# Rotary halves of queries and keys swapped by SBUF transfers instead of a product on TensorE

### Which function is being tuned?

```python
def rotate_half(x):
    x1, x2 = jnp.split(x, 2, axis=-1)
    return jnp.concatenate([-x2, x1], axis=-1)
...
    q = q * cos * scale + rotate_half(q) * sin * scale
    k = k * cos / scale + rotate_half(k) * sin / scale
...
def _layer(x, wqkv, qs, ksc, wo, lg, lb, w1, b1, w2, b2):
    h = shift_token(x)
    qkv = h @ wqkv
    q, k, v = jnp.split(qkv, 3, axis=-1)          # 8 heads of 64
    q = l2norm(q) * qs
    k = l2norm(k) * ksc
    q, k = rotary_xpos(q, k)
    o = local_attention(q, k, v)                  # windows of 128 look at themselves and the one before
    x = x + o @ wo
    ...                                           # then the MLP
```

### Which lines change?

The scaled copy `xe` is now written before the squares. SyncE then copies its four groups of 32 partitions crosswise into a new buffer `xs`, by four transfers of 64 KB within SBUF for q and four for k in each window; the semaphore of the rotation product is replaced by one for q and one for k that the transfers raise. VectorE multiplies `xs` instead of the PSUM buffer, and the signs are in the sine tables. The two products with `rot64`, its load and the PSUM buffer `p_ro` are gone. TensorE's projections wait for the squares as well, since these now come second. The loads that SyncE issued at the start of the stage are issued after the transfers of the first window.

```diff
-        p_ss, p_ro = s.ps("p_ss"), s.ps("p_ro")
+        p_ss = s.ps("p_ss")
...
             @block.sync
             def _(sp):
-                fetch(sp, s_ahead, ahead)
+                def swapped(i, x):
+                    sp.wait_ge(s_x1, upto(i, 2, x + 1))
+                    sp.wait_ge(s_rt, max(0, upto(i - 1, 2, x + 1)))
+                    for b in range(4):
+                        to = 32 * (b ^ 1)
+                        sp.dma_start(xs[to:to + 32, x, :], xe[32 * b:32 * b + 32, x, :]).then_inc(s_ro[x], 16)
+
+                for i in range(n_win):
+                    for x in range(2):
+                        swapped(i, x)
+                    if i == 0:
+                        fetch(sp, s_ahead, ahead)
                 fetched(sp, s_ahead, ahead)
...
                 def project_q(i):
                     pe.wait_ge(s_gx, i + 1)
                     pe.wait_ge(s_x1, 2 * i)
+                    pe.wait_ge(s_sq, 2 * i)
...
                 def project_k(i):
                     pe.wait_ge(s_x1, 2 * i + 1)
+                    pe.wait_ge(s_sq, 2 * i + 1)
...
-                def turn(i, x):
-                    pe.wait_ge(s_x1, upto(i, 2, x + 1))
-                    pe.wait_ge(s_rt, upto(i, 2, x))
-                    pe.matmul(p_ro[:, :], g["rot64"][:, :], xe[:, x, :], start=True, stop=True).then_inc(s_ro, 1)
...
                         squares(n, 1)
-                        turn(n, 0)
                     if attend:
                         values(i, 0)
                         transposes(i, 2)
-                    if more:
-                        turn(n, 1)
...
                 def scaled(i, x):
+                    act.wait_ge(s_pq if x == 0 else s_pk, i + 1)
                     act.wait_ge(s_ad, 2 * i)
-                    act.wait_ge(s_ro, 2 * i)
+                    act.wait_ge(s_ro[x], 64 * i)
                     act.activation(xe[:, x, :], (p_q, p_k)[x][:, :], ACT.Copy, scale=gam[:, x:x + 1]).then_inc(s_x1, 1)
...
                     if more:
+                        scaled(n, 0)
                         square(n, 0)
-                        scaled(n, 0)
...
                 def rotated(i, x):
-                    dve.wait_ge(s_ro, upto(i, 2, x + 1))
+                    dve.wait_ge(s_ro[x], 64 * (i + 1))
                     dve.wait_ge(s_qe if x == 0 else s_ke, i)
                     t_ = tab[:, 2 * x + 1:2 * x + 2, WIN + off(i):2 * WIN + off(i)].to_broadcast([P, HM, WIN])
-                    dve.tensor_tensor(halves(tb[:, x]), halves(p_ro[:, :]), t_, ALU.mult).then_inc(s_rt, 1)
+                    dve.tensor_tensor(halves(tb[:, x]), halves(xs[:, x]), t_, ALU.mult).then_inc(s_rt, 1)
...
     tab = np.stack([np.concatenate([x.T, x.T], 0) for x in tabs], 1).astype(np.float32)
+    tab[:, 1::2] *= np.where(i % 64 < 32, -1.0, 1.0).astype(np.float32)[:, None, None]
```

More of the change, by code:

```diff
@@ L1355, in window_stage @@
         p_s = [s.ps(f"p_s{e}") for e in range(2)]
-        names = "ini gx pq pk pv qe ke ve sc mx ex rs pr tr tea teb o oe wo out ss ro sq x1 n rn a rt ad ahead".split()
+        names = "ini gx pq pk pv qe ke ve sc mx ex rs pr tr tea teb o oe wo out ss roq rok sq x1 n rn a rt ad ahead".split()
         (s_ini, s_gx, s_pq, s_pk, s_pv, s_qe, s_ke, s_ve, s_sc, s_mx, s_ex, s_rs, s_pr, s_tr, s_tea, s_teb,
-         s_o, s_oe, s_wo, s_out, s_ss, s_ro, s_sq, s_x1, s_n, s_rn, s_a, s_rt, s_ad,
+         s_o, s_oe, s_wo, s_out, s_ss, s_roq, s_rok, s_sq, s_x1, s_n, s_rn, s_a, s_rt, s_ad,
          s_ahead) = (s.sem(x) for x in names)
-        s_te = (s_tea, s_teb)
+        s_te, s_ro = (s_tea, s_teb), (s_roq, s_rok)
         YL, Z = g["YL"], g["Z"]
-        sq, xe, n2, ta, tb = (s.sb(n, [P, 2, 512]) for n in ("sq", "xe", "n2", "ta", "tb"))
-        p_ss, p_ro = s.ps("p_ss"), s.ps("p_ro")
+        sq, xe, xs, n2, ta, tb = (s.sb(n, [P, 2, 512]) for n in ("sq", "xe", "xs", "n2", "ta", "tb"))
+        p_ss = s.ps("p_ss")
         p_k, p_w = p_q, p_v
@@ L1564, in _ @@
                 squares(0, 0)
-                turn(0, 0)
                 project_k(0)
                 squares(0, 1)
-                turn(0, 1)
                 project_v(0)
@@ L1625, in body @@
                     if more:
+                        scaled(n, 1)
                         square(n, 1)
-                        scaled(n, 1)
                     if attend:
@@ L1640, in _ @@
                 for x in range(2):
+                    scaled(0, x)
                     square(0, x)
-                    scaled(0, x)
                 roots(0)
@@ L2299, in build @@
         g["part_dram"] = nc.dram_tensor("part_dram", [3, P, 4, T], BF16, kind="Internal").ap()
-        g["late_loads"] = loads([(n, [P, P], d[n]) for n in ("ident", "blk64", "rot64")])
+        g["late_loads"] = loads([(n, [P, P], d[n]) for n in ("ident", "blk64")])
         masks = loads([(n, [P, P], d[n], BF16) for n in ("idb", "mkq")] + [("mqk", [P, 512], d["mqk"])])
@@ L2352, in constants @@
     c["blk64"] = (i[:, None] // 64 == i[None, :] // 64).astype(np.float32)
[L2354 to L2357, removed]
     c["idb"] = bf(np.eye(P))
```

### Where does the old version spend its time?

One profiled execution on the slowest core, in us unless ns is written; L12 is line 12 of the kernel. 1 busy time (PEld: TensorE's weight loads), 2 busy tenths in 40 slices (PEclk: granted clock), 3 DMA queues, 4 the chain that ended last, 5 costly groups with the idle time before them and its releaser, 6 DMA issues. The chain is left out here.

```text
span 917.6 us, 12107 instructions; the slowest of 8 cores (911.5 to 917.6 us)
## 1 busy us (share of the span) xinstructions
PE 743.5 (81%) x4160; PEld 457.6 (50%) x4160; DVE 445.2 (49%) x1127; ACT 389.7 (42%) x849; POOL 104.1 (11%) x139
## 2 busy tenths in 40 slices
PE   5866999989659888779878375799976978999497
PEld 2412343433138777655444133466654754666386
DVE  3749778821435455640482633366642214466322
ACT  2510656666533334211332322666743317566331
POOL 1060000010000000000000001423210023232000
PEclk9965899999988998879999697999998979799887
DMA  8460920000400000010000532300000000000000
GB/s 219 165 140 15 178 76 13 8 10 11 138 1 1 1 2 1 1 48 0 1 1 0 170 106 78 117 1 2 1 1 0 1 1 0 1 1 2 1 0 24
DMA packets 25068, 35.24 MB, mean 38 GB/s; under 512 B 5304, under 2 KB 16056, under 8 KB 24880
## 3 DMA queue, kind: packets, MB, share of 16 engines
q1 hardware_dynamic: 25008, 34.47, 14.0%
HBM read 28.18 MB, written 3.70 MB: 35 GB/s over the span
## 5 line engine op out<-in xcount | busy, mean ns | idle before, releaser
L815 ACT ACTIVATE ca_pt<-ca_p_s 128x512 f32<-128x512 f32 (+3 forms) x192 | 79.7, 497 | 76.6 <-PE ca_p_s L689 65.3
L652 PE MATMUL ca_p<-ca_ks,ca_qs 96*128 96x512 bf16 (+3 forms) x152 | 51.3, 363 | 21.0 <-PEq L96 11.1
L833 DVE CUSTOM_DVE_ANT_0 g_Y<-ca_p,g_mqk 128x256 f32<-128x256 f32 (+3 forms) x98 | 45.6, 491 | 23.3 <-PE ca_p L652 13.9
L686 PE MATMUL ca_p_s<-ca_qs,ca_ks 99*128 99x512 bf16 (+3 forms) x192 | 51.4, 336 | 2.4 <-DMA ca_qs<-ca_mt 2.1
L1606 ACT ACTIVATE lo_pr<-lo_p_s,lo_nm 128x256 f32<-128x256 f32 (+1 forms) x80 | 35.9, 459 | 36.4 <-DVE lo_nm L1674 36.2
L652 PEld LDWEIGHTS ca_p<-ca_ks,ca_qs 96*128 96x128 bf16 x152 | 14.5, 101 | 62.9 <-DVE ca_mp L833 22.1
L698 PE MATMUL ca_p_o<-ca_pt,ca_vg 128*32 128x512 f32 (+3 forms) x384 | 41.7, 506 | 0.2
L1674 DVE TENSOR_REDUCE lo_nm<-lo_p_s 128x2 f32<-128x512 f32 (+1 forms) x40 | 24.7, 658 | 32.4 <-PE lo_p_s L1487 32.4
L1441 PE MATMUL lo_p_q<-lo_gx,g_lo_wq 128*128 128x128 f32 x176 | 28.8, 332 | 13.9 <-POOL lo_gx L1417 13.9
L836 DVE TENSOR_REDUCE ca_mp<-ca_p 128x1 f32<-128x512 f32 x54 | 35.2, 681 | 6.2 <-PE ca_p L652 5.8
L1423 POOL TENSOR_TENSOR lo_ta<-lo_xe,g_tab 128x512 f32<-128x512 f32 x22 | 27.9, 1269 | 76.2 <-ACT lo_xe L1587 74.9
(11 more groups left out here) (355 smaller groups left out, 1661.9 us busy)
## 6 DMA issues: line engine op xcount, KB each, us to landing
g_ml_w<-in_mlp_w_dram SPq DMA_DIRECT2D x2, 1536.0 KB, 14.6
ca_qs<-part_dram SPq DMA_DIRECT2D x18, 128.0 KB, 5.3
ca_ks<-part_dram SPq DMA_DIRECT2D x18, 128.0 KB, 7.3
g_wmod<-in_wmod_dram SPq DMA_DIRECT2D x1, 1536.0 KB, 12.9
part_dram<-sp_part SPq DMA_DIRECT2D x6, 256.0 KB, 2.9
part_dram<-g_part SPq DMA_DIRECT2D x6, 256.0 KB, 3.0
g_tab<-in_tab_dram SPq DMA_DIRECT2D x1, 1536.0 KB, 11.0
g_ml_w<-in_mlp_w_dram SPq DMA_DIRECT2D x2, 768.0 KB, 15.0
```

Of the source, the lines that this page charges most:

```text
L652: pe.matmul(bank[:, 0:c1 - c0], qs[r][0:R0, j, t * P:(t + 1) * P], ks[r][0:R0, j, c0:c1], start=True, stop=True).then_inc(s_s1, 1)
L686: ins = pe.matmul(p_s[j][:, c0:512], ks[u][0:R0 + 3, j, kt * P:(kt + 1) * P], qs[u][0:R0 + 3, j, n * 512 + c0:(n + 1) * 512], start=True, ...
L815: act.activation(pt[:, st % 2, j, c0:512], p_s[j][:, c0:512], ACT.Exp).then_inc(s_ex, 1)
L833: ins = dve.tensor_tensor_reduce(kept[:, n % 2, 0:c1 - c0], bank[:, 0:c1 - c0], mqk[:, 512 - (c1 - c0):512], 1.0, -3.0e38, ALU.add, ALU.ma ...
```

### What were the times without the change?

| | before |
|---|---|
| time, median of 3 runs | 923.79 us (920.93 to 923.82) |
| profiled execution, its own time | 919.66 us |
| its span, slowest of 8 cores | 917.6 us (others from 911.5) |
| PE busy | 743.5 us, 81% |
| DVE busy | 445.2 us, 49% |
| ACT busy | 389.7 us, 42% |
| GpSimd (POOL) busy | 104.1 us, 11% |
| L1464 PE, sums of squares | 44 matmuls, mean 651 ns |
| L1427 POOL, sum of the two products | 22, mean 1308 ns |
| L1423 POOL, cosine product | 22, mean 1269 ns |

### Did it help?

Change in run time: +1.4%.

The changed kernel took 935.75 us (median; 934.18 to 938.39) against 922.91 us: a ratio of 1.0145, 95% interval 1.0114 to 1.0176. That is 13 us slower, above the range of 920.0 to 932.0 us. Executions in which the cores of a die show a lower granted clock and run some per cent longer are left out of every time and ratio here. The profiled execution of the changed kernel was the slowest of its four (938.39 us).

The account below looks back on a forecast made before the run. ScalarE's roots, then VectorE's queries and keys, were taken to decide when steady-window scores start, not TensorE alone. The terms 5.5 + 1.5 - 2.8 - 1.0 = 3.2 us gave 927.0 us, slower by 0.35%; range 920.0 to 932.0 us.

Parts of the forecast that it names:

- The removed products are off the path: Steady windows: the rotation products, 27.7 us over 22 halves, lie beside ScalarE's roots; most of what is removed becomes TensorE waits.
- The second window of layer 0: Layer 0, second window: transfers waiting behind the shifted weight loads cost 3.9 us and TensorE's longer pause 1.6 us, together 5.5 us.
- the term for the pause: Layer 0, second window: TensorE starts after a longer pause and stays at half clock for longer, an estimated 1.6 us.
- the later squares: Three opening windows: squaring after scaling costs 0.5 us in each, 1.5 us.
- The loads' place: Layer 0: loads start near 576.5 instead of 564 us, second-window transfers wait behind them, scores come 3.9 us later.
- The chain behind the landing: Layer 0, second window: rotations 1.4 us, GpSimd sums 2.6 us less 0.7 us overlap, key product 0.7 us, scores at 598.6 us.
- The steady windows: Seven windows gain 0.4 us each, 2.8 us, half of the possible 0.8 us.
- that claim about the keys' sum: Steady windows: transfers need no turn in TensorE's order, so the keys' sum can end before ScalarE's root, up to 0.8 us gained.
- the gain of 0.8 us: Steady windows: query product 1.50 us while GpSimd added keys, 0.69 us where not yet adding; up to 0.8 us a window.
- The opening windows and layer 1's second window: Later squares cost 0.5 us in three opening windows, 1.5 us; layer 1's second window, where keys came late, gains 1.0 us.
- The prediction's best case: Second window's transfers slip between the loads and every steady window gains 0.8 us: 919.5 us; chance of faster 0.22.

### Why was the prediction wrong, point by point?

The main cause: the swapped copies come later than TensorE's product did, and in the opening of a layer no attention work covers that. In layer 0 the first window's late copies held up the projection of the second window, and the second window's copies then landed behind 4.5 MB of loads. There the distance between the first two key products grew from 12.2 to 21.5 us. Without the transfers (the sine product reading the unswapped copy, the loads issued at the start of the layer again) it was 13.1 us, and the kernel took 1.0056 times the time of the kernel before instead of 1.0145; so the transfers and their queue are worth 0.9%, about 8 us of the 13.

**The removed products are off the path: right in the steady windows.** The prediction said that most of the TensorE work it removed would turn into waits, since ScalarE's roots and VectorE's products decide when scores start. With the transfers in place and the products put back with their result unread, the steady windows took 19.85 us instead of 19.7, and the ratio was 1.0169 instead of 1.0145, a difference inside the intervals. In the openings of the two layers the products did cost 1.1 and 0.8 us. The prediction's size of 27.7 us for them is too large: 44 matmuls of 617 ns are 27.2 us laid end to end, and as they overlap TensorE was busy for 23.5 us.

**The second window of layer 0: right in kind, too small.** The forecast was 3.9 us for the swaps that queue behind the loads and 1.6 us for a longer pause of TensorE and more time at half clock, 5.5 us; measured were 9.3 us. The step that failed is the term for the pause: it measured 4.4 us. This is the difference between 17.5 us, with the loads issued after the layer's last transfers, and 13.1 us without transfers. SyncE needs 0.575 us to issue each of four transfers and the last lands 2.0 us later: from the start of the scaled keys to the sine product 4.6 us passed with nothing ahead in the queue. In the first window that delay holds up GpSimd's sums and, behind them in its order, the copy of the next input, which itself took 1.46 us beside VectorE's products instead of 0.52 us. So the next projection started 0.98 us after the first key product, where it starts 1.74 us ahead of it without transfers, and after the pause it ran at half clock, 3.78 us instead of 2.05 us: 2.7 and 1.7 us. From the scaled keys to the key product 8.6 us passed with and without transfers, so that in the second window itself the landing was hidden once no loads stood in the queue. Another 0.9 us (13.1 against 12.2 us) stayed without any transfers, where 0.5 us had been forecast for the later squares.

The loads' place measured 4.0 us, near the 3.9 us forecast for them, but that is partly chance. With the loads issued first in the kernel before, or delayed there with nobody queueing behind them, the time was the same (ratio 1.000). The first load left 14.3 us into the stage instead of 12.5 us, for the most part because the issue of the first window's transfers, 0.575 us each, had been left out. The chain behind the landing was short-counted: 6.6 us from the sine products to the scores instead of 4.0 us, because GpSimd takes the keys' cosine product only after the queries' sum and its instructions took up to 1.75 us. And 0.9 of the 4.0 us were TensorE at half clock for longer.

The landing of 2.0 us is close to a rule of the Trainium skill, DMA: Bandwidth & Descriptors ("Anatomy of one DMA — SWDGE (gpsimd) path"): a fixed cost of about 2.0 us for each DMA, given there for transfers issued by GpSimd. Here SyncE's transfers of 64 KB within SBUF took 1.9 us at least and 2.0 us in the median from issue to landing.

**The steady windows: wrong in sign.** The forecast was 0.4 us less for each, since the keys' sum was to end before the root; measured were 0.7 us more in layer 0 and 0.6 us more in layer 1. The step that failed is that claim about the keys' sum. GpSimd's program order is queries' cosine, queries' sum, keys' cosine, keys' sum, and the queries' sum waits for VectorE, which first takes the norms of the keys. These come later, as the squares now follow the scaled copy. In a steady window of layer 1 the queries' sum started 0.29 us later (14.85 us after the previous key product instead of 14.56), the keys' cosine product took 1.54 us instead of 1.27 and the keys' sum 1.70 us instead of 1.27, with 0.47 us of slack before: 0.29 + 0.27 + 0.43 - 0.47 = 0.5 us of the 0.6 us measured. The key product waited for GpSimd's sum in 9 of 11 windows, 11.8 us in all, against 2 windows and 2.3 us before.

The transfers themselves have little part in it: without them the steady distance was 19.61 us in both layers. In layer 0 they add at most 0.2 us, as there the keys' sine product waited for its transfer in most steady windows (0.54 to 0.97 us on core 1). Putting the squares first again gave back 0.2 to 0.3 us. Letting GpSimd take both cosine products before both sums brought the distance from 19.8 and 19.6 us to 18.9 and 18.7 us, below the 19.06 us of the kernel before; this shows that GpSimd's chain decided in the changed kernel.

**What the gain of 0.8 us rested on.** The prediction took the query product's 0.69 us in the second window of layer 0 for what it costs where GpSimd is not yet adding. The rows that follow there say more:

```profile
592.10 1.71 POOL L1427 TENSOR_TENSOR lo_tb<-lo_tb,lo_ta 128x512 f32<-128x512 f32 x1
593.85 0.74 DVE L1669 TENSOR_TENSOR lo_kt<-lo_tb,lo_n 128x512 f32<-128x512 f32 x1 [1.15 <-POOL lo_tb L1427]
```

GpSimd's sum began 0.10 us after the query product, took 1.71 us instead of 1.27, and the key product waited for it. The collision had changed sides and was still paid for. That is what the steady windows of the changed kernel do: query product 0.69 us, sum 1.70 us.

**VectorE's operand moved from PSUM to SBUF: not in the prediction.** The sine product took 691 to 693 ns in each of 22 calls before and up to 1805 ns after; GpSimd's sum went from 1308 to 1434 ns in the mean and its cosine product from 1269 to 1348 ns. The Trainium skill, SBUF — State Buffer ("Who interferes with whom"), says that, outside VectorE's two-port modes, a VectorE instruction with two SBUF inputs contends with a GpSimd instruction that reads SBUF and that one with a single SBUF input does not; by that rule, the 22 equal durations with one operand in PSUM and the spread with both in SBUF agree. The keys' cosine product, which ran beside the sine product, is 0.27 us of the 0.6 us above; no run put this operand back into PSUM alone.

**The opening windows and layer 1's second window.** Forecast were 0.5 us more in three opening windows and 1.0 us less in layer 1's second. Layer 0's opening took 0.7 us more, layer 1's 0.4 us less, and layer 1's second window 0.9 us more: there too the key product waited for the keys' sum, as it had before. The prediction's best case, 919.5 us, does not follow from its own terms either: 923.8 + 1.5 - 5.6 - 1.0 is 918.7 us.

**The clock at the end of layer 0: open.** Before, the last window and its hand-over to the MLP took 19.24 us on all cores. After, it took 19.25 to 23.5 us, 1.4 us more in the mean, with the clock falling from 1.0 to 0.5, from 2.4 to 1.2 GHz, some 10 us after the last key product on four cores. The prediction had no term for it. It falls as well with TensorE's products put back and with no load under way, so neither is the cause. It fell on seven cores with the loads issued last and on two with GpSimd's new order, and in one execution each on none without the transfers or with the squares first again. What picks the cores is not settled. In layer 1 the clock gave back: the third window, which in the kernel before took 23.9 us with the clock at 0.5 for about 10 us, took 21.0 to 21.3 us on five cores.

### What carries over to other kernels?

Before moving work from one engine to transfers, price the first pass of the pipeline by itself: there the issue time of each transfer, its landing, and what stands behind it in the consumers' program order are all exposed, and loads in the same queue come on top. Then read the program order of every engine that takes part, slow side engines included. Here the place of one 1.3 us instruction, on an engine that is 12% busy, was worth 0.8 to 1.0 us in each steady window, and TensorE's two pairs of products 0.1 to 0.2 us. And when two engines collide over SBUF, look at both: a short time of the one can be the long time of the other.

### What did the runs show of the hardware?

- Four transfers of 32 partitions by 2 KB within SBUF, issued one after the other by SyncE, cost 0.575 us of issue each (median of 88), so a pair of swaps takes SyncE 4.6 us a window; in the median each landed 2.0 us after its issue, and up to 9.7 us behind loads.
- The same instruction on VectorE varied between 680 and 1805 ns once both of its operands lay in SBUF beside a busy GpSimd, and by 2 ns with one of them in PSUM.
- When VectorE's query product and GpSimd's sum met over SBUF, the one that began second was the long one: 1.50 us for the product and 1.27 us for the sum when the sum began first (821.64 against 821.95 us), 0.69 us and 1.70 us when the product began first (844.50 against 844.62 us).
- With one program and equal instruction streams, TensorE's granted clock dropped to half on some cores and not on others, which was worth up to 4.2 us in one stretch of some 20 us.
